# Another order of VectorE's instructions at the head of the cross attention's query loop

## The chip, the cores and the metric

One Trainium2 chip, all 8 cores. Each core computes one half (128 rows) of one of the four sequences; the cores don't exchange anything. The time is the device time of the slowest core, in microseconds. A profile is one profiled execution; its views are of single cores.

## The reference

A decoder layer with three blocks, each followed by a residual add and a layer norm: causal self attention with rotary positions (32 heads of 16), cross attention, and a feed-forward block with two chosen low-rank experts. The change lies in the cross attention, which is, cut to what matters:

```
def rmsnorm(x, w):
    var = mean(x * x, axis=-1)
    return w * (x * rsqrt(var + eps))
q = (x1 @ q_proj_w.T)        # 32 heads of 128: 8 groups of 4 heads
k, v = ctx @ k_proj_w.T, ctx @ v_proj_w.T    # 8 heads of 128, 64 places
q, k = rmsnorm(q, q_norm_w), rmsnorm(k, k_norm_w)
attn = softmax(q @ k.T * scale + mask)
out = (attn @ v) @ o_proj_w.T
x2 = layernorm(x1 + out)
```

## The kernel before, in words

Every engine has its own program, written out by hand in the order in which it is to run; semaphores tie them together. So an instruction that waits holds everything behind it on its engine. Large products are made in three passes: a weight is split into a high part (rounded) and a low part (the rest), the left side too, and high by high, high by low and low by high are added up (PASSES).

The part that matters is the query loop of the cross attention, over 8 groups g of four heads. A chunk g of the query weights is 128x2048 per core, loaded by SyncE's queue into one of seven slots `raw`.

- VectorE makes its high part (`wq_high`, L694, into one of three `high` buffers; for chunk 2 ScalarE does it) and its low part (`wq_low`, L699, in place of the raw values).
- TensorE computes query g in 12 matmuls (`query_passes`, L1120), after `queries_ready(g)` has waited for both parts. In the middle of query i it puts two things: from i = 3 on the turn of the softmax input of group i - 3 (`turn_cross`, L898, waits for `xp_norm`) and the turn of query i - 1 (`turn_queries`, L898). Behind query i it computes the scores of group i - 1 (`cross_scores`, L1151), which for a group above 0 wait until VectorE has read the scores of the group before (`sc_sb`). In rounds 3, 4 and 5 it adds the outputs of groups 0, 1 and 2 (`outputs`, L1174); the others come after the loop.
- ScalarE copies query g out (L378), sums its squares (`query_squares`, L526), copies the turned query out, and takes the exponentials (`cross_exps`, L539). Its order in round i is: turned softmax input i - 3, turned query i - 1, exponentials i - 2, query i, squares i.
- GpSimd takes the power -0.5 of the mean squares (`query_root`, L330), group by group, and after group 0 that of the first layer norm.
- VectorE, beside the two parts of the weights: `query_square(g)` (L776) makes the mean square from ScalarE's sums; `cross_scores(g)` (L784) reads the scores out of PSUM, scaled by GpSimd's root and with the mask added, in four instructions, and waits for TensorE's scores and for the root; `cross_max(g)` (L790); `cross_norm(g)` (L794 and L796) waits for the exponentials, and its result is what `turn_cross(g)` waits for; `cross_low(g)` (L800) is the low part of the turned softmax input.

VectorE's order before, from the end of the first layer norm on: low 2; mean square 0, high 3, low 3; scores 0, maximum 0, mean square 1, high 4, low 4, norm 0; scores 1, maximum 1, low part of softmax 0, mean square 2, high 5, low 5, norm 1, scaled x1; and so on, with high and low of chunk i + 2 in round i.

The last lines that set this order are those of the loop:

```
for i in range(XG):
    if i >= 2:
        cross_scores(i - 2)
        cross_max(i - 2)
    ...
    if HI_SLOTS <= i + 2 < XG:
        wq_high(i + 2)
        wq_low(i + 2)
    if i >= 2:
        cross_norm(i - 2)
```

Of the kernel before, what the change touches and what calls it, by code (L numbers as in the profile page):

```python
# [14 lines left out]
ALU = mybir.AluOpType  # L15
ACT = mybir.ActivationFunctionType
AX = mybir.AxisListType
F32 = mybir.dt.float32
# [7 lines left out]
KC = E // P  # L26
# [5 lines left out]
XH, XG, XD, XS = 32, 8, 128, 64  # L32
# [11 lines left out]
SLOTS, HI_SLOTS = 7, 3  # L44
# [6 lines left out]
def decoder_layer(nc, xT, x, ctxT, mask, wqkv, qkvb, wout, outb, wqT, wkT, wvT, woT, qn, kn,  # L51
                  gateT, baseT, baseb, loraAT, loraB, rope, ident, causal, out):
    with ExitStack() as ctx:
        base_at = 16512

        def at(name, kb, shape, dt):
            return nc.alloc_sbuf_tensor_at(name, shape, dt, offset=base_at + int(kb * KB))
# [7 lines left out]
        raw = [at(f"raw{s}", 8 * s, [P, KC, 512], F32) for s in range(SLOTS)]  # L65
        low = [at(f"low{s}", 8 * s, [P, KC, 512], F32R) for s in range(SLOTS)]
        high = [at(f"high{s}", 56 + 8 * s, [P, KC, 512], F32R) for s in range(HI_SLOTS)]
# [68 lines left out]
        def cols(first, n):  # L136
            return small[:, first:first + n]
# [6 lines left out]
        def xq(g, what):  # L144
            return cols(XQ + 24 * (g % 2) + 4 * what, XR)
# [20 lines left out]
        wq_hi, wq_hi_act, wq_lo, q_mm, qn_sb, q_sq, q_ms, q_r = map(  # L166
            sem, ("wq_hi", "wq_hi_act", "wq_lo", "q_mm", "qn_sb", "q_sq", "q_ms", "q_r"))
# [61 lines left out]
        def key_of(tile, g):  # L229
            return tile[:, g // 4, g % 4]  # L230
# [19 lines left out]
        def wq_high_done(g):  # L250
            if g == WQ_BY_ACT:
                return wq_hi_act, 1
            return wq_hi, g + 1 - (g > WQ_BY_ACT)


        def cross_bank(g):
            return 0 if g == XG - 1 else 4
# [326 lines left out]
        def _(dve):  # L584
            tt = nc.vector.tensor_tensor
# [38 lines left out]
            for half, here in enumerate((d_x, d_x2)):  # L624
                ks = slice(2 * half, 2 * half + 2)
# [62 lines left out]
            def wq_high(g):  # L688
                chunk_here(dve, WQ0 + g)
                if g < HI_SLOTS:  # L690
                    dve.wait_ge(qkv_mm, 5)
                else:
                    dve.wait_ge(q_mm, g - HI_SLOTS + 1)
                nc.vector.tensor_copy(high[g % HI_SLOTS][:], raw[(WQ0 + g) % SLOTS][:]).then_inc(wq_hi, 1)  # L694

            def wq_low(g):
                s = (WQ0 + g) % SLOTS
                dve.wait_ge(*wq_high_done(g))
                tt(low[s][:], raw[s][:], high[g % HI_SLOTS][:].bitcast(F32), ALU.subtract).then_inc(wq_lo, 1)  # L699

            def add_half(n, half, total, product, residual):

# [28 lines left out]
            for u in range(UNITS):  # L731
                if u in TO_ROWS:
                    att_rows(TO_ROWS[u])
                if u == 1:
                    keys_normed()
                other_out(u)
                if u + 2 < UNITS:
                    score_max(u + 2)
                if u == 0:
                    key_means()  # L740
                for p in vw_in(u):
                    vw_low(p)
                if u == UNITS - 2:
                    wq_high(0)
                if u == UNITS - 1:
                    wq_low(0)
# [10 lines left out]
            for half in range(2):  # L757
                dve.wait_ge(x1_hi, half + 1)
                ks = slice(2 * half, 2 * half + 2)
                tt(x1T[1][:, ks], heads(ps[:, X1_BANKS[half], 0:2 * P], 2), x1T[0][:, ks].bitcast(F32), ALU.subtract  # L760
                   ).then_inc(x1_lo, 1)
            vw_low(VW_AFTER[3])
            wq_low(1)
            spread(0, cen1[:])


            dve.wait_ge(ln_ve, 1)
            nc.vector.tensor_scalar(cols(EPS_VE, 1), cols(LN1 + 8, 1), EPS, None, ALU.mult).then_inc(ln_eps, 1)
            wq_low(2)


            def query_square(g):
                dve.wait_ge(q_sq, XR * (g + 1))
                if g == 0:
                    dve.wait_ge(ln_eps, 1)
                nc.vector.tensor_scalar(xq(g, 1), xq(g, 0), 1.0 / XD, cols(EPS_VE, 1), ALU.mult, ALU.add).then_inc(q_ms, 1)  # L776

            def cross_scores(g):
                dve.wait_ge(sc_mm, g + 1)
                dve.wait_ge(q_r, g + 1)  # L780
                if g >= 2:
                    dve.wait_ge(xt_mm, g - 1)
                for j in range(XR):
                    nc.vector.scalar_tensor_tensor(out=xprob[:, g % 2, j], in0=ps[:, cross_bank(g), j * XS:(j + 1) * XS],  # L784
                                                   scalar=cols(XQ + 24 * (g % 2) + 8 + j, 1), in1=maskx[:],
                                                   op0=ALU.mult, op1=ALU.add).then_inc(sc_sb, 1)

            def cross_max(g):
                dve.wait_ge(sc_sb, XR * (g + 1))
                nc.vector.tensor_reduce(xq(g, 3), xprob[:, g % 2], AX.X, ALU.max, negate=True).then_inc(xp_max, 1)  # L790

            def cross_norm(g):
                dve.wait_ge(xp_exp, XR * (g + 1))
                nc.vector.reciprocal(xq(g, 5), xq(g, 4)).then_inc(xp_rec, 1)  # L794
                dve.wait_ge(xp_rec, g + 1)
                tt(xprob[:, g % 2], xprob[:, g % 2], over(xq(g, 5), XS), ALU.mult).then_inc(xp_norm, 1)  # L796

            def cross_low(g):
                dve.wait_ge(xt_hi, g + 1)
                tt(xprobT[1][:, g % XT_SLOTS], heads(ps[:, turn_bank(g), 0:2 * P], 2),  # L800
                   xprobT[0][:, g % XT_SLOTS].bitcast(F32), ALU.subtract).then_inc(xt_lo, 1)

            for i in range(XG):
                if i >= 2:
                    cross_scores(i - 2)
                    cross_max(i - 2)
                if i >= 3:
                    cross_low(i - 3)
                if i >= 1:
                    query_square(i - 1)  # L810
                if HI_SLOTS <= i + 2 < XG:
                    wq_high(i + 2)
                    wq_low(i + 2)
                if i >= 2:
                    cross_norm(i - 2)
                if i == HI_SLOTS:
                    dve.wait_ge(ln_rstd, 1)
                    nc.vector.tensor_scalar(x1[:], cen1[:], cols(LN1 + 9, 1), None, ALU.mult).then_inc(x1_done, 1)
# [75 lines left out]
        def _(pe):  # L894
# [229 lines left out]

            def queries_ready(g):
                pe.wait_ge(*wq_high_done(g))
                pe.wait_ge(wq_lo, g + 1)
                if g >= 2:
                    pe.wait_ge(qn_sb, g - 1)
                    pe.wait_ge(q_sq, XR * (g - 1))  # L1130
# [9 lines left out]
            def cross_scores(g):  # L1140
                pe.wait_ge(qt_sb, g + 1)
                if g == 0:
                    pe.wait_ge(ck_done, 1)
                if g == XG - 1:

                    pe.wait_ge(qn_sb, XG - 1)
                    pe.wait_ge(q_sq, XR * (XG - 1))
                elif g >= 1:
                    pe.wait_ge(sc_sb, XR * g)
                for j in range(XR):  # L1150
                    last = mm(ps[:, cross_bank(g), j * XS:(j + 1) * XS], qTx[:, g % 2, j * P:(j + 1) * P], key_of(kTx, g),  # L1151
                              start=True, stop=True)
                last.then_inc(sc_mm, 1)
# [25 lines left out]
            for i in range(XG):  # L1179
                queries_ready(i)  # L1180
                if i == 0:
                    for half in range(2):
                        pe.wait_ge(x1_hi, half + 1)
                        query_passes(0, PASSES[0:2], (2 * half, 2 * half + 1), half == 0, False)
                    for half in range(2):
                        pe.wait_ge(x1_lo, half + 1)
                        query_passes(0, PASSES[2:], (2 * half, 2 * half + 1), False, half == 1)
                    continue
                query_passes(i, PASSES, (0, 1), True, False)
                if i >= 3:  # L1190
                    turn_cross(i - 3)
                turn_queries(i - 1)
                query_passes(i, PASSES, (2, 3), False, True)
                cross_scores(i - 1)
                if i in OUT_ROUNDS:
                    outputs(OUT_ROUNDS[i])
# [118 lines left out]
```

## Time and profile before

| what | us |
|---|---|
| timed runs, median of 3 | 149.53 (149.24 to 149.62) |
| profiled execution, device time | 149.01 |
| its span on core 7, the slowest | 147.1 |
| TensorE busy in the span (core 7) | 133.3 |
| VectorE busy | 108.1 |
| ScalarE busy | 88.0 |
| GpSimd busy | 27.5 |

Per core, in the profiled execution: the span, and the granted clock of TensorE over 95 to 100 us (1.00 is 2.4 GHz, 0.50 is 1.2 GHz; these are the two levels).

| core | 0 | 1 | 2 | 3 | 4 | 5 | 6 | 7 |
|---|---|---|---|---|---|---|---|---|
| span, us | 145.7 | 145.0 | 146.8 | 144.6 | 146.1 | 146.4 | 146.5 | 147.1 |
| clock 95 to 100 | 1.00 | 1.00 | 1.00 | 1.00 | 0.66 | 1.00 | 0.68 | 0.68 |

Each core's times count from its own first instruction. In a timeline row, the first number is the start, the second the duration (of several merged instructions, the whole stretch), and a bracket at the end gives the engine's idle time before it and the instruction whose end ended it. Durations overlap a little: an instruction starts before the end of an independent one ahead of it, so what an instruction costs its engine is read from start to start.

### The profile page before, as it was taken

How to read it: one execution, taken by the hardware profiler on the slowest of the kernel's cores; microseconds unless marked ns; L12 is line 12 of the kernel's file. 1: busy time of each engine (PE TensorE's matmuls, PEld its weight loads, DVE VectorE, ACT ScalarE, POOL GpSimd, SP SyncE). 2: the span in 40 equal slices, each digit the busy share in tenths (PEclk: the TensorE clock that was granted, in tenths of full speed). 3: DMA queues.
4: the chain of work that ended last, by engine and by line, in shares of the span. 5: the costliest groups of instructions: out<-in, count | busy, mean ns of one | idle time of the engine just before them, and what ended most of it. 6: DMA issues, size and time to landing. Idle time of an engine off the chain costs nothing.

```text
span 147.1 us, 2507 instructions; the slowest of 8 cores (144.6 to 147.1 us)
## 1 busy us (share of the span) xinstructions
PE 133.3 (91%) x841; PEld 90.8 (62%) x841; DVE 108.1 (73%) x217; ACT 88.0 (60%) x301; POOL 27.5 (19%) x29
## 2 busy tenths in 40 slices
PE   6489999999999999999999899769999998998950
PEld 2258878863435444454442587569899887896940
DVE  4299995552238757875799999999799866769761
ACT  3396937564857888689295345736549489631201
POOL 8400062300014000000000009523225112200101
PEclk9959999999999999999999999968999999999996
DMA  3899999999999999999625999870000000000002
GB/s 66 239 336 282 346 336 330 339 356 336 260 210 372 312 361 298 373 330 301 218 118 214 276 283 334 259 281 9 0 0 2 0 4 0 2 0 0 4 0 71
DMA packets 8510, 28.90 MB, mean 196 GB/s; under 512 B 1841, under 2 KB 2993, under 8 KB 5810
## 3 DMA queue, kind: packets, MB, share of 16 engines
q1 hardware_dynamic: 8208, 28.56, 59.9%
q10 hardware_dynamic: 290, 0.19, 0.5%
q8 instruction: 7, 0.11, 0.3%
q14 instruction: 5, 0.04, 0.1%
HBM read 28.48 MB, written 0.26 MB: 195 GB/s over the span
## 4 chain that ended last, share of the span: by engine, by line
PE 62%; DVE 15%; issue 9%; DMA 5%; SPq 3%; ACT 2%; POOLq 1%; POOL 0%; DVEq 0%; ACTq 0%
PE ps L898 15%; PE ps L1043 11%; PE ps L1120 8%; PE ps L1174 7%; DMA raw<-in_wqkv 5%; PE ps L940 5%; DVE low L699 4%; PE ps L1029 3%; PE ps L1151 3%; PE ps L914 3%; PE ps L1060 3%; SPq L278 3%; PE ps L1001 2%; DVE low L591 2%; PE ps L1003 2%
## 5 line engine op out<-in xcount | busy, mean ns | idle before, releaser
L330 POOL TENSOR_TENSOR small<-small 128x4 f32<-128x4 f32 (+1 forms) x12 | 16.9, 1409 | 99.0 <-DVE small L776 66.3
L1120 PE MATMUL ps<-high,x1T 128*128 128x512 f32 x64 | 24.1, 421 | 1.1 <-DVE low L699 0.7
L699 DVE TENSOR_TENSOR low<-raw,high 128x2048 fp32r<-128x2048 f32 x8 | 18.3, 2289 | 0.2
L1043 PE MATMUL ps<-raw,vTx 128*64 128x512 f32 x64 | 17.0, 616 | 0.0
L451 ACT ACTIVATE prob<-ps,small 128x256 f32<-128x256 f32 x32 | 14.7, 482 | 1.3 <-DVE small L655 1.3
L914 PE MATMUL ps<-high,xs 128*128 128x512 f32 x40 | 13.6, 405 | 2.0 <-ACT high L378 2.0
L1120 PEld LDWEIGHTS ps<-high,x1T 128*128 128x128 f32 x64 | 12.6, 197 | 3.9 <-issue 1.7
L662 DVE COPY probT<-ps 128x512 f32<-128x512 f32 x8 | 5.5, 690 | 11.8 <-PE ps L898 11.8
L378 ACT ACTIVATE vw<-ps 128x512 fp32r<-128x512 f32 x16 | 9.6, 608 | 6.2 <-PE ps L1043 6.2
L1174 PE MATMUL ps<-vw,xprobT 128*128 128x256 f32 x96 | 13.2, 288 | 0.0
L1120 PE MATMUL ps<-low,x1T 128*128 128x512 f32 x32 | 13.0, 405 | 0.0
L539 ACT ACTIVATE xprob<-xprob,small 128x64 f32<-128x64 f32 x32 | 10.7, 337 | 2.6 <-DVE small L790 2.6
L1174 PEld LDWEIGHTS ps<-vw,xprobT 128*128 128x128 f32 x96 | 11.9, 190 | 0.1
L898 PEld LDWEIGHTS ps<-identf,prob 128*128 128x128 f32 x64 | 6.8, 140 | 7.6 <-issue 7.6
L655 DVE TENSOR_REDUCE small<-ps 128x4 f32<-128x1024 f32 x8 | 9.7, 1222 | 1.9 <-PE ps L1003 1.6
L674 DVE TENSOR_TENSOR vw<-ps,vw 128x512 fp32r<-128x512 f32 x16 | 10.4, 683 | 0.5 <-ACT vw L378 0.5
L378 ACT ACTIVATE high<-raw 128x512 fp32r<-128x512 f32 (+1 forms) x13 | 9.5, 729 | 1.7 <-DMA raw<-in_wqkv 1.6
L898 PE MATMUL ps<-identf,prob 128*128 128x128 f32 x64 | 10.4, 285 | 0.0
L914 PEld LDWEIGHTS ps<-high,xs 128*128 128x128 f32 x40 | 7.7, 192 | 3.8 <-ACT high L378 2.4
L1151 PEld LDWEIGHTS ps<-kTx,qTx 128*128 128x128 f32 x64 | 8.2, 191 | 1.3 <-issue 0.6
L378 ACT ACTIVATE xprobT<-ps 128x256 fp32r<-128x256 f32 x8 | 3.0, 381 | 9.5 <-PE ps L898 9.5
L914 PE MATMUL ps<-low,xs 128*128 128x512 f32 x20 | 8.3, 416 | 0.4 <-DVE low L591 0.2
(149 smaller groups left out, 264.1 us busy)
## 6 DMA issues: line engine op xcount, KB each, us to landing
raw<-in_woT SPq DMA_DIRECT2D x8, 1024.0 KB, 13.3
raw<-in_wqT SPq DMA_DIRECT2D x8, 1024.0 KB, 7.3
raw<-in_wqkv SPq DMA_DIRECT2D x12, 256.0 KB, 7.8
raw<-in_wvT SPq DMA_DIRECT2D x2, 1024.0 KB, 11.2
raw<-in_wkT SPq DMA_DIRECT2D x2, 1024.0 KB, 15.9
raw<-in_wout SPq DMA_DIRECT2D x1, 1024.0 KB, 11.3
raw<-in_baseT SPq DMA_DIRECT2D x1, 1024.0 KB, 10.9
xraw<-in_xT SPq DMA_DIRECT2D x2, 256.0 KB, 6.2
```

The lines of the kernel that those rows point to most:

```text
L330: return nc.gpsimd.tensor_tensor(dst, src, cols(MHALF, n), ALU.pow)
L378: return nc.scalar.activation(dst, src, ACT.Copy)
L451: nc.scalar.activation(prob[:, u % 2, j], scores_of(u, j), ACT.Exp, bias=negmax_of(u, j), accum_out=cols(DEN + h, 1)).then_inc(p_exp, 1)
L539: nc.scalar.activation(p, p, ACT.Exp, bias=cols(XQ + 24 * (g % 2) + 12 + j, 1), accum_out=cols(XQ + 24 * (g % 2) + 16 + j, 1)).then_inc(xp ...
L674: tt(vw[p][1][:], ps[:, vw_bank(p), :], vw[p][0][:].bitcast(F32), ALU.subtract).then_inc(vw_lo, 1)
L699: tt(low[s][:], raw[s][:], high[g % HI_SLOTS][:].bitcast(F32), ALU.subtract).then_inc(wq_lo, 1)
L898: return nc.tensor.transpose(dst, src, identf[:])
L914: last = mm(ps[:, t, :], xs[a][:, k, own], (high, low)[b][n][:, k], start=False, stop=k == KC - 1 and i == 2)
L1043: last = mm(ps[XS * i:XS * (i + 1), vw_bank(p), :], key_of(vTx, g), raw[(WO0 + g) % SLOTS][:, 2 * (p % 2) + i], start=True, stop=True)
L1120: last = mm(ps[:, g % 2, :], x1T[a][:, k], w[:, k], start=first and n == 0, stop=final and n == len(ks) * len(passes) - 1)
L1151: last = mm(ps[:, cross_bank(g), j * XS:(j + 1) * XS], qTx[:, g % 2, j * P:(j + 1) * P], key_of(kTx, g), start=True, stop=True)
L1174: last = mm(ps[:, OUT_BANKS[half], outs], xprobT[a][:, g % XT_SLOTS, i], vw[2 * g + i][b][:, outs], start=g == i == n == 0, stop=g == XG - ...
```

## The change

VectorE's order at the head of the query loop is rewritten. The low part of chunk 2 is made in two halves (contraction blocks 0 and 1, then 2 and 3), with the mean square of group 0 between them. The scores and the maximum of group 0 and the mean square of group 1 come ahead of low 3, and norm 0 comes right after it, ahead of high 4 and low 4. From round 3 on the order is as before. To count the halves, `wq_lo` now rises by 4 for a whole chunk, and TensorE waits for 4 (g + 1).

```diff
-            def wq_low(g):
+            def wq_low(g, ks=slice(0, KC)):
                 s = (WQ0 + g) % SLOTS
                 dve.wait_ge(*wq_high_done(g))
-                tt(low[s][:], raw[s][:], high[g % HI_SLOTS][:].bitcast(F32), ALU.subtract).then_inc(wq_lo, 1)
+                tt(low[s][:, ks], raw[s][:, ks], high[g % HI_SLOTS][:, ks].bitcast(F32), ALU.subtract
+                   ).then_inc(wq_lo, ks.stop - ks.start)
...
-            wq_low(2)
+            wq_low(2, slice(0, 2))
...
-            for i in range(XG):
-                if i >= 2:
-                    cross_scores(i - 2)
-                    cross_max(i - 2)
+            query_square(0)
+            wq_low(2, slice(2, KC))
+            wq_high(3)
+            for i in range(2, XG):
+                cross_scores(i - 2)
+                cross_max(i - 2)
                 if i >= 3:
                     cross_low(i - 3)
-                if i >= 1:
-                    query_square(i - 1)
-                if HI_SLOTS <= i + 2 < XG:
+                query_square(i - 1)
+                if i == 2:
+                    wq_low(3)
+                    cross_norm(0)
+                if i + 2 < XG:
                     wq_high(i + 2)
                     wq_low(i + 2)
-                if i >= 2:
+                if i >= 3:
                     cross_norm(i - 2)
...
-                pe.wait_ge(wq_lo, g + 1)
+                pe.wait_ge(wq_lo, KC * (g + 1))
```

VectorE's order after the change, to be set against the one above: low 2 first half, mean square 0, low 2 second half, high 3; scores 0, maximum 0, mean square 1, low 3, norm 0, high 4, low 4; scores 1, maximum 1, and on as before. The diff above is whole but for the lines that stay.

## Rows read from the trace of the kernel before

**Rows 1.** Timeline of core 7, TensorE: start us, us, what, idle before and its releaser
```profile
88.57 0.48 PE L1120 MATMUL ps<-high,x1T 128*128 128x512 f32 x1
...
92.24 1.08 PE L1151 MATMUL ps<-kTx,qTx 128*128 128x64 f32 x8 [0.20 <-DVE xprob L784]
...
96.75 0.68 PE L898 MATMUL ps<-identf,xprob 128*128 128x128 f32 x2 [2.00 <-DVE xprob L796]
```

**Rows 2.** Timeline of core 7, VectorE
```profile
85.45 2.28 DVE L699 TENSOR_TENSOR low<-raw,high 128x2048 fp32r<-128x2048 f32 x1
87.65 0.23 DVE L776 TENSOR_SCALAR small<-small 128x4 f32<-128x4 f32 x1
87.78 1.22 DVE L694 CAST high<-raw 128x2048 fp32r<-128x2048 f32 x1
89.03 2.29 DVE L699 TENSOR_TENSOR low<-raw,high 128x2048 fp32r<-128x2048 f32 x1
91.25 0.85 DVE L784 SCALAR_TENSOR_TENSOR xprob<-ps,small,maskx 128x64 f32<-128x64 f32 x4
...
92.60 1.22 DVE L694 CAST high<-raw 128x2048 fp32r<-128x2048 f32 x1
...
96.06 0.17 DVE L794 RECIPROCAL small<-small 128x4 f32<-128x4 f32 x1
...
96.61 0.85 DVE L784 SCALAR_TENSOR_TENSOR xprob<-ps,small,maskx 128x64 f32<-128x64 f32 x4
```

**Rows 3.** Timeline of core 2, TensorE
```profile
97.64 0.44 PE L898 MATMUL ps<-identf,xprob 128*128 128x128 f32 x2 [1.98 <-DVE xprob L796]
...
109.43 0.44 PE L898 MATMUL ps<-identf,xprob 128*128 128x128 f32 x2
```

**Rows 4.** Timeline of core 2, VectorE
```profile
108.95 0.43 DVE L796 TENSOR_TENSOR xprob<-xprob,small 128x256 f32<-128x256 f32 x1
...
118.04 0.18 DVE L794 RECIPROCAL small<-small 128x4 f32<-128x4 f32 x1 [1.28 <-ACT xprob L539]
```

**Rows 5.** Windows, core 7, then core 6 (window, us, busy by engine, granted clock, DMA)
```profile
95.00:100.00 5.00, 3.25 (x11) 2.87 (x12) 4.90 (x12) 2.59 (x14) 1.47 (x1) 0.68 0.67 259
...
19.00:25.00 6.00, 4.47 (x28) 3.89 (x29) 4.43 (x10) 3.62 (x7) 2.26 (x3) 1.00 1.01 347
```

**Rows 6.** Timelines of core 7, then core 2, VectorE: first add, second layer norm
```profile
133.63 0.42 DVE L704 SCALAR_TENSOR_TENSOR sum<-ps,x 128x256 f32<-128x256 f32 x1
...
133.20 0.42 DVE L704 SCALAR_TENSOR_TENSOR sum<-ps,x 128x256 f32<-128x256 f32 x1
```

**Rows 7.** Spans and clocks of the cores
```profile
core 2: 146.8 us, clock 0.981
```

**Rows 8.** Costliest groups of the page, VectorE
```profile
L674 DVE TENSOR_TENSOR vw<-ps,vw 128x512 fp32r<-128x512 f32 x16 | 10.4, 683 | 0.5 <-ACT vw L378 0.5
```

**Rows 9.** Timeline of core 7, ScalarE
```profile
85.19 0.23 ACT L526 ACTIVATION_READ_ACCUMULATOR squares<-ps 128x1 f32 x1
...
90.68 0.60 ACT L378 ACTIVATE qTx<-ps 128x512 f32<-128x512 f32 x1 [1.09 <-PE ps L898]
92.59 0.35 ACT L539 ACTIVATE xprob<-xprob,small 128x64 f32<-128x64 f32 x1 [1.31 <-DVE small L790]
...
93.84 0.19 ACT L539 ACTIVATION_READ_ACCUMULATOR xprob<-xprob,small 128x1 f32 x1
```

**Rows 10.** Timeline of core 7, GpSimd
```profile
87.95 1.93 POOL L330 TENSOR_TENSOR small<-small 128x4 f32<-128x4 f32 x1 [42.18 <-DVE small L776]
...
117.15 1.01 POOL L330 TENSOR_TENSOR small<-small 128x4 f32<-128x4 f32 x1 [3.84 <-DVE small L776]
```

**Rows 11.** Timelines of core 7, early: GpSimd, then VectorE
```profile
19.92 0.71 POOL L349 CAST stk<-causf 128x32 fp32r<-128x32 f32 x1
...
19.61 0.92 DVE L607 TENSOR_TENSOR rot<-rot,turned_cos 128x512 f32<-128x512 f32 x1
20.45 1.29 DVE L591 TENSOR_TENSOR low<-raw,high 128x512 fp32r<-128x512 f32 x2
```

## The prediction

> **What bounds the kernel now.** I read the waits of TensorE first. On core 7, the slowest, TensorE is idle for 2.00 us just before 96.75, waiting for VectorE's L796, the normalised softmax input of group 0 [rows 1]. That is the wait that the change aims at, and all eight cores show it. The other wait of these rows is 0.20 us before the scores of group 1, for VectorE's L784.
>
> Then I asked what VectorE did meanwhile. In its own rows it is never idle there: from 85.45 to 96.61 each instruction starts when the one before lets it [rows 2]. It does the low part of chunk 2, the mean square of group 0, high and low of chunk 3, scores, maximum and mean square, high and low of chunk 4, and only then L796. So the 2 us of TensorE are a symptom. Does VectorE stay the bound behind them? Core 2 answers: its VectorE has no idle time at all from 84 us until the 1.28 us before 118.04, and its TensorE, after the stall that ends at 97.64, is held by L796 again at 109.43, 0.06 us after VectorE finished that instruction (108.95 + 0.43 = 109.38) [rows 3, 4]. Between these points core 2 goes at VectorE's pace, whoever waits where. An order that only swaps VectorE's instructions can't bring 109.43 nearer.
>
> Core 7 differs by its clock. Over 95 to 100 its granted clock is 0.68 on average, a stretch at 1.2 GHz among 2.4 GHz, that begins where TensorE comes back from the 2 us of idleness [rows 5]. By the table of the cores, 4, 6 and 7 have this slow stretch, the other five keep 1.00. Its price is read from the turn of group 0 to the first add of the second layer norm: 133.63 - 96.75 = 36.88 us on core 7, 133.20 - 97.64 = 35.56 on core 2, so 1.32 us [rows 1, 3, 6]. Core 2 still has a span of 146.8 against 147.1, because it reached this stage nearly 0.9 us later (97.64 against 96.75) [rows 7].
>
> **The change, part by part.** No arithmetic goes away; one subtraction of 128x2048 becomes two of 128x1024. I walk core 7's VectorE through the new order.
> - The split. 128x512 takes 0.683 us [rows 8], 128x2048 2.28 us [rows 2]; a straight line between them gives 1.22 us for 128x1024. Instructions that don't depend on each other start about 0.08 us before the last one ends (2.28 long, next start after 2.20) [rows 2], so a half costs 1.14 us and the split 2 x 1.14 - 2.20 = 0.08 us.
> - The mean square of group 0 starts at 85.45 + 1.14 = 86.59 instead of 87.65. ScalarE's squares are finished at 85.42 [rows 9], so it doesn't wait. It costs 0.13 us wherever it stands. The second half runs from 86.72 to 87.94, and query 2 wants it at 88.57 [rows 1]: covered, with 0.6 us to spare.
> - High 3 is at 87.86. What follows it now (the scores of group 0) doesn't need it, so 1.14 us pass instead of the 1.25 to the dependent L699 [rows 2]: 0.11 us saved. VectorE reaches the scores at 89.00, where it was 91.25.
> - **The new wait.** The scores need GpSimd's root of group 0. Its start follows the mean square and goes from 87.95 to about 86.89. The root takes 1.93 us beside a cast, 1.01 us where VectorE runs no wide operation [rows 10]. The 1.93 us ended 0.88 us behind the cast that ran from 87.78 to 89.00, and I read it so: the root gets its operands when the wide operation ends, and is done 0.88 us later. Now it starts beside the second half, which ends at 87.94, so it would be done at 88.82, before 89.00: wait 0. But the cast of high 3 starts right at that half's end and may keep it out until 89.08: done at 89.96, VectorE at 90.02, wait 1.0. Between them stand the early rows: a GpSimd cast that alone takes 0.35 us took 0.71 us and ended at 20.63, which is 0.10 us after VectorE's L607 ended (20.53), though VectorE's next two-operand subtraction had started at 20.45 [rows 11]. GpSimd gets in between two wide operations. Not shown is whether it can also write its result while a cast runs; if not, it ends just behind 89.08, a wait of 0.2. I take 0.15 us, ends 0 and 1.0.
> - Scores, maximum and mean square 1 take 92.60 - 91.25 = 1.35 us [rows 2] and end at 90.50; low 3 takes until 92.71. ScalarE starts the exponentials at 91.18 (some 0.5 after the start of its copy at 90.68) and needs 94.03 - 92.59 = 1.44 us: 92.62 [rows 9], so the normalisation finds them ready, with 0.1 us of margin; without the wait for the root it would itself wait some 0.05. It takes 96.61 - 96.06 = 0.55 us, and then high and low of chunk 4 take 96.06 - 92.60 = 3.46 us [rows 2]. VectorE starts the scores of group 1 at 92.71 + 0.55 + 3.46 = 96.72, before it was 96.61. **Net: 0.11 us later**, and so for all behind it on a core that VectorE paces.
> - TensorE. The scores of group 1 no longer wait, so they start at 92.24 - 0.20 = 92.04 and query 3, about 0.8 behind, could start at 92.8, where its low part is just done (92.71 and the 0.08 of overlap); say 92.9. The turn of group 0 stands half a query behind, at about 94.4 instead of 96.75, and its wait is gone. But the next scores stand where the last ones stood in their round (92.04 - 88.57 = 3.47 behind the query's start [rows 1]), at about 96.4. They need VectorE's scores of group 1, done at 96.72 + 0.85 = 97.57: idle for some 1.2 us. The rest of the old idleness comes back at the turn of group 1, behind low 5. The stall is late work moved, not removed: one of 2.0 us becomes about 0.1, 1.2 and 1.0.
> - The slow clock. Clock fell on three of eight cores behind 1.98 to 2.00 us of idleness. Near 1.2 us stands core 6 at 19 to 25 us, with 6.00 - 4.47 = 1.53 us of idleness and the clock at 1.00 throughout [rows 5]. So I take it that the clock stays up, and cores 4, 6 and 7 get their 1.32 us back.
>
> The Trainium skill (SBUF — State Buffer, section Who interferes with whom) says that GpSimd shares a pair of ports with VectorE, that a VectorE instruction with two SBUF inputs or in a two-port mode holds it, and that the second to issue blocks fully. The early rows agree that each blocks the other: L607 there took 0.92 us. Taken strictly, with cast behind subtraction, it makes the 1.0 us end of the wait; that is rival B.
>
> **Sum.** Core 2: 146.8 + 0.1 = 146.9. Core 7: 147.1 - 1.3 + 0.1 = 145.9. The slowest of the profiled execution becomes core 2, 0.2 us below core 7: 149.01 - 0.2 = 148.8. The median of the timed runs, 149.53, stands 0.52 above that execution. Which core is late at this stage and which loses the clock seem to be separate draws; a late core that also loses it would stand at 146.8 + 1.3 = 148.1, 1.0 above core 7's 147.1, so an excess of half a microsecond is easily such a run. The changed kernel can't have it. I give it 0.1 us of the 0.52 and forecast 148.9 us, 0.4% below the median. A difference of 0.3% (0.45 us) is about what a measurement of this kernel can tell from none.
>
> **Rivals.**
> A. Clock falls all the same, behind the new idleness of 1.2 us or of 1.0. For it: nothing shows 1.2 us to be safe in this stage. Then only the 0.1 us of VectorE counts, 149.5 to 149.7. Chance 0.2.
> B. Slower: the root stays out until the cast of high 3 ends. All cores wait 1.0 us at 89.00. It decides as soon as the root ends behind 89.0. Core 2: 146.8 + 1.0 = 147.8, that is 149.01 + 0.7 = 149.7 in the profiled execution, up to 150.0 with the slower draws. Against it: [rows 11]. Chance 0.13.
> C. TensorE, not VectorE, is the bound, and the 2.00 and 0.20 us are both gained: 149.5 - 2.2 = 147.3. Against it: core 2's VectorE without idle time to 116.8 and TensorE held at 109.43. Chance 0.05.
> D. The mechanism as forecast, but the draws of lateness hide the clock's share, since the slowest core is mostly one that never lost it: 149.1 to 149.5. Chance 0.15.
> The forecast case keeps 0.47, with 148.3 to 149.1.
>
> **Numbers.** Faster than by 0.3% (below 149.08): nearly all of the forecast case and C, 0.5. Within: A, D and a little of the first, 0.36. Slower: most of B, 0.14. The range takes in the forecast case, A, D and most of B: 148.2 to 149.9.
>
> **What would show it.** Right: TensorE's 2 us before the first turn gone, VectorE's scores of group 1 within 0.2 us of their old distance from low 2 (11.16 us, [rows 2]), a TensorE wait of about 1.2 us for L784 in its place, VectorE still without idle time to about 117 us, granted clock 1.00 from 90 to 130 on all cores, and all cores alike from low 2 to the second layer norm. Wrong: VectorE idle before the first L784 for GpSimd (B); clock below 1 behind the new waits (A); the turn of group 2 more than 0.5 us nearer on cores with a full clock (C).

## The result, and the profile after

The changed kernel takes 149.18 us in the median of 20 runs, the kernel before 149.67 us in 20 runs beside it. The ratio is 0.9964, with a 95% interval of 0.9949 to 0.9978: faster by 0.4%. Disturbed runs, up to 163 us in both kernels, are left out of the ratio, but not of the medians. The profiled execution took 148.77 us, of which 147.0 is the span of core 3.

Four cores of that execution (us from the first to the last instruction, mean granted clock). Before, cores 4, 6 and 7 lost clock in the stretch that matters here:

```profile
core 3: 147.0 us, clock 0.999
core 4: 145.7 us, clock 0.999
...
core 6: 146.3 us, clock 0.994
core 7: 145.6 us, clock 0.990
```

Core 3 is the slowest now. The windows of it (busy time by engine, granted clock, DMA) show the clock at 1.00 in the stretch where core 7 had 0.68 [rows 5]; by windows of all cores it is 1.00 from 30 to 130 us on all eight:

```profile
95.00:100.00 5.00, 3.76 (x26) 3.10 (x25) 4.86 (x10) 2.01 (x9) 0.87 (x2) 1.00 0.87 247
100.00:105.00 5.00, 4.05 (x26) 3.32 (x26) 4.83 (x10) 2.85 (x14) 1.40 (x1) 1.00 0.14 57
```

The timeline of core 3, TensorE, answers to [rows 1, 3]:

```profile
85.23 0.47 PE L1125 MATMUL ps<-high,x1T 128*128 128x512 f32 x1 [0.72 <-DVE low L699]
...
92.63 1.00 PE L1156 MATMUL ps<-kTx,qTx 128*128 128x64 f32 x8
93.74 0.47 PE L1125 MATMUL ps<-high,x1T 128*128 128x512 f32 x1
...
95.20 0.38 PE L903 MATMUL ps<-identf,xprob 128*128 128x128 f32 x2
...
98.63 1.08 PE L1156 MATMUL ps<-kTx,qTx 128*128 128x64 f32 x8 [1.24 <-DVE xprob L785]
...
103.53 0.44 PE L903 MATMUL ps<-identf,xprob 128*128 128x128 f32 x2 [0.95 <-DVE xprob L797]
...
109.70 0.44 PE L903 MATMUL ps<-identf,xprob 128*128 128x128 f32 x2 [0.19 <-DVE xprob L797]
```

The 2.00 us ahead of the turn of group 0 are gone: the scores of group 1 (92.63) and query 3 (93.74) follow without a wait that the view shows, and the turn of group 0 is at 95.20. In their place stand 1.24 us before the scores of group 2 (98.63), which have to wait until VectorE has read those of group 1, 0.95 before the turn of group 1 and 0.19 before that of group 2. The sum is 2.38 us, more than the 2.20 of before. What is gone is the single long wait.

The timeline of core 3, VectorE, answers to [rows 2, 4]:

```profile
86.21 1.23 DVE L699 TENSOR_TENSOR low<-raw,high 128x1024 fp32r<-128x1024 f32 x1
87.35 0.22 DVE L777 TENSOR_SCALAR small<-small 128x4 f32<-128x4 f32 x1
87.48 1.22 DVE L699 TENSOR_TENSOR low<-raw,high 128x1024 fp32r<-128x1024 f32 x1
88.62 1.22 DVE L694 CAST high<-raw 128x2048 fp32r<-128x2048 f32 x1
89.99 0.86 DVE L785 SCALAR_TENSOR_TENSOR xprob<-ps,small,maskx 128x64 f32<-128x64 f32 x4 [0.16 <-POOL small L330]
...
91.35 2.29 DVE L699 TENSOR_TENSOR low<-raw,high 128x2048 fp32r<-128x2048 f32 x1
...
93.76 0.43 DVE L797 TENSOR_TENSOR xprob<-xprob,small 128x256 f32<-128x256 f32 x1
94.10 1.22 DVE L694 CAST high<-raw 128x2048 fp32r<-128x2048 f32 x1
95.42 2.29 DVE L699 TENSOR_TENSOR low<-raw,high 128x2048 fp32r<-128x2048 f32 x1
97.63 0.85 DVE L785 SCALAR_TENSOR_TENSOR xprob<-ps,small,maskx 128x64 f32<-128x64 f32 x4
...
105.47 1.22 DVE L694 CAST high<-raw 128x2048 fp32r<-128x2048 f32 x1
106.80 2.29 DVE L699 TENSOR_TENSOR low<-raw,high 128x2048 fp32r<-128x2048 f32 x1
...
118.32 0.18 DVE L795 RECIPROCAL small<-small 128x4 f32<-128x4 f32 x1 [1.22 <-ACT xprob L539]
```

The reader is to see four things. The two halves of low 2 stand around the mean square (87.35). The scores (89.99) wait 0.16 us for GpSimd. Behind a cast the low part starts 1.32 or 1.33 us later (94.10 to 95.42, 105.47 to 106.80), where it was 1.25 [rows 2]. And from 89.99 to 118.32 there is no other wait: VectorE has as little idle time as before.

GpSimd's roots of groups 0 and 1 on core 3 (the first row is from a window that ends before the next operation, in which it stands alone):

```profile
87.65 2.22 POOL L330 TENSOR_TENSOR small<-small 128x4 f32<-128x4 f32 x1 [41.15 <-DVE small L777]
```

```profile
91.52 3.83 POOL L330 TENSOR_TENSOR small<-small 128x4 f32<-128x4 f32 x1 [1.28 <-DVE small L777]
99.49 1.91 POOL L330 TENSOR_TENSOR small<-small 128x4 f32<-128x4 f32 x1 [4.13 <-DVE small L777]
```

The root of group 0 ended at 89.87, 0.03 us behind the cast of high 3 (88.62 + 1.22 = 89.84), and the scores started at 89.99. That is 1.37 us after the start of that cast, where 1.14 would have done without a wait: from start to start the wait costs 0.23 us, more than the 0.16 in its bracket, since an instruction that has to wait doesn't overlap the one ahead of it.

One stretch serves to compare all kernels, and is called the stage from here on: from the first matmul of query 1 (the row with the wait of 0.72, of 0.69 to 0.73 elsewhere) to the first add of the second layer norm. Before it takes 47.84 us on core 0 (84.38 to 132.22), whose clock stays at 1.00, and 133.63 - 84.48 = 49.15 us on core 7, whose clock falls. After it takes 133.49 - 85.23 = 48.26 us on core 3. So the change costs a core with a full clock 0.42 us, and gives a core that lost the clock 0.89.

### The profile page after: what moved, and what is told of

Its sections match the earlier page's. It is cut to its first block, busy times and chain, and to the rows that moved or that the text cites. A ratio compares the mean times of both kernels' runs of the same rounds, so it can differ in the third digit from the quotient of the medians.

```text
span 147.0 us, 2517 instructions; the slowest of 8 cores (145.6 to 147.0 us)
## 1 busy us (share of the span) xinstructions
PE 133.7 (91%) x841; PEld 90.6 (62%) x841; DVE 107.7 (73%) x218; ACT 87.8 (60%) x301; POOL 28.0 (19%) x29
## 4 chain that ended last, share of the span: by engine, by line
PE 62%; DVE 17%; issue 9%; DMA 4%; POOL 2%; ACT 2%; POOLq 1%; SPq 0%; DVEq 0%; ACTq 0%
PE ps L903 14%; PE ps L1048 11%; PE ps L919 11%; DVE low L699 6%; PE ps L945 5%; PE ps L1179 5%; DMA raw<-in_wqkv 4%; PE ps L1125 4%; PE ps L1034 3%; PE ps L1065 3%; DVE high L694 2%; PE ps L1006 2%; DVE xprob L785 2%; POOL small L330 2%; PE ps L1156 2%
## 5 line engine op out<-in xcount | busy, mean ns | idle before, releaser
L330 POOL TENSOR_TENSOR small<-small 128x4 f32<-128x4 f32 (+1 forms) x12 | 17.6, 1494 | 97.3 <-DVE small L777 64.7
L1125 PE MATMUL ps<-high,x1T 128*128 128x512 f32 x64 | 23.4, 408 | 1.2 <-DVE low L699 0.7
L699 DVE TENSOR_TENSOR low<-raw,high 128x2048 fp32r<-128x2048 f32 (+1 forms) x9 | 18.5, 2051 | 0.4
L919 PE MATMUL ps<-high,xs 128*128 128x512 f32 x40 | 14.3, 424 | 1.6 <-ACT high L378 1.6
L1125 PEld LDWEIGHTS ps<-high,x1T 128*128 128x128 f32 x64 | 12.0, 188 | 4.0 <-issue 1.9
L1125 PE MATMUL ps<-low,x1T 128*128 128x512 f32 x32 | 12.5, 392 | 0.0
L1156 PE MATMUL ps<-kTx,qTx 128*128 128x64 f32 x64 | 8.2, 271 | 1.2 <-DVE xprob L785 1.2
L694 DVE CAST high<-raw 128x2048 fp32r<-128x2048 f32 x7 | 8.5, 1220 | 0.0
```

The lines of the kernel that those rows point to most:

```text
L330: return nc.gpsimd.tensor_tensor(dst, src, cols(MHALF, n), ALU.pow)
L699: tt(low[s][:, ks], raw[s][:, ks], high[g % HI_SLOTS][:, ks].bitcast(F32), ALU.subtract).then_inc(wq_lo, ks.stop - ks.start)
L919: last = mm(ps[:, t, :], xs[a][:, k, own], (high, low)[b][n][:, k], start=False, stop=k == KC - 1 and i == 2)
L1125: last = mm(ps[:, g % 2, :], x1T[a][:, k], w[:, k], start=first and n == 0, stop=final and n == len(ks) * len(passes) - 1)
```

## The experiments

Stages are those of core 0. In the profiled executions of all ten experiments the clock is at 1.00 from 80 to 130 us, on all eight cores.

**1. Only the clock: fillers in the old order (e1_fill, e6_fill3).** The kernel before, with 8 or 3 matmuls without use put into TensorE's idle time ahead of the turn of group 0:

```diff
+                if i == 3:
+                    for _ in range(FILL):
+                        mm(ps[:, OUT_BANKS[0], :], x1T[0][:, 0], x1T[0][:].rearrange("p k t -> p (k t)"),
+                           start=True, stop=True)
                 if i >= 3:
                     turn_cross(i - 3)
```

> The kernel before, with eight extra 128x512 matmuls (about 0.23 us each, 1.8 us in all, result unused) on TensorE just ahead of the turn of group 0; VectorE's order is the old one. Theory (the gain is the clock's alone, VectorE's way is not shorter): TensorE's idleness of 1.98 us there shrinks to about 0.2 us, the granted clock stays at 1.00 from 90 to 130 us on all cores, from the turn of group 0 to the first add of the second layer norm every core takes 35.56 us, and the time falls by 0.4% to 0.7%, since the 0.3 to 0.4 us by which the changed kernel's VectorE is slower are not paid. Rival (the new order itself brings the gain): no clock or order of VectorE is needed, time as before within 0.3%.

> The kernel before with three extra matmuls ahead of the turn of group 0, where e1_fill has eight: about 1.3 us of idleness are left there, as much as the longest wait of the changed kernel (1.24 us). Theory (1.98 us are enough for the clock to fall on some cores, 1.3 us are not): clock 1.00 on all eight cores, ratio 0.993 to 0.997, as e1_fill. Rival (the length hardly matters, any wait there loses the clock on some cores, and the changed kernel was spared for another reason): 0.65 to 0.7 over 95 to 100 us on one to three cores, ratio 0.998 to 1.001.

With 8 fillers the ratio was 0.9951 (0.9934 to 0.9969), with 3 it was 0.9956 (0.9912 to 0.9999). The timelines of core 0, TensorE, with 8 and then with 3:

```profile
93.76 1.98 PE L1192 MATMUL ps<-x1T 128*128 128x512 f32 x8
95.91 0.44 PE L898 MATMUL ps<-identf,xprob 128*128 128x128 f32 x2 [0.17 <-DVE xprob L796]
```

```profile
95.26 0.86 PE L1192 MATMUL ps<-x1T 128*128 128x512 f32 x3
97.40 0.44 PE L898 MATMUL ps<-identf,xprob 128*128 128x128 f32 x2 [1.28 <-DVE xprob L796]
```

No instruction of VectorE moved, and the stage kept its 47.84 and 47.81 us. All that the fillers can change is how long TensorE is idle: 0.17 or 1.28 us instead of 1.98. The clock then stayed at 1.00 on all eight cores, and that alone is worth at least as much as the whole change. So the gain of the change is the clock's. The timed runs agree: over all cores of the runs that these ratios rest on, the mean granted clock was 0.981 in the kernel before and 0.987 with 8 fillers, 0.983 and 0.989 beside 3, and the mean span of a core fell from 146.93 to 146.40 us and from 146.48 to 145.90. The second run also answers what rival A asked: 1.28 us of idleness at this place leaves the clock up.

**2. The counter (e2_one).** The changed kernel, with the counter of the low parts rising by 1 per instruction instead of by the number of its slices (4):

```diff
-                   ).then_inc(wq_lo, ks.stop - ks.start)
+                part.then_inc(wq_lo, 1)
...
-                pe.wait_ge(wq_lo, KC * (g + 1))
+                pe.wait_ge(wq_lo, g + 1 + (g >= 2))
```

> The changed kernel, but the counter of low parts rises by one for each instruction, not by 4 for a chunk. In the changed kernel every low part that follows its own high part starts 1.32 us after it, before it was 1.25 us. Theory (the increment by four costs that 0.07 to 0.08 us): 1.25 us again, from the first matmul of query 1 to the turn of group 2 24.25 us instead of 24.47, ratio to the kernel before about 0.995. Rival (it is the place of the code, or the slice): 1.32 us stays, 24.47 us.

The ratio to before is 0.9976 (0.9949 to 1.0003) where about 0.995 was expected; it can't tell this kernel from the changed one, but the trace can. The timelines of core 0, TensorE and then VectorE:

```profile
85.70 0.47 PE L1125 MATMUL ps<-high,x1T 128*128 128x512 f32 x1 [0.69 <-DVE low L699]
...
109.93 0.44 PE L903 MATMUL ps<-identf,xprob 128*128 128x128 f32 x2
```

```profile
94.54 1.22 DVE L694 CAST high<-raw 128x2048 fp32r<-128x2048 f32 x1
95.80 2.29 DVE L699 TENSOR_TENSOR low<-raw,high 128x2048 fp32r<-128x2048 f32 x1
...
99.69 1.22 DVE L694 CAST high<-raw 128x2048 fp32r<-128x2048 f32 x1
100.94 2.29 DVE L699 TENSOR_TENSOR low<-raw,high 128x2048 fp32r<-128x2048 f32 x1
```

The low parts follow their casts after 1.26 and 1.25 us again. Query 1 to the turn of group 2 takes 109.93 - 85.70 = 24.23 us, where the changed kernel takes 109.70 - 85.23 = 24.47, and the stage 48.00 instead of 48.26. The rise by 4 costs 0.07 to 0.08 us for each pair of cast and low part. Why an increment of 4 should delay the instruction that carries it isn't shown, only that it goes with it.

**3. Without the split (e3_nosplit).** The changed kernel, low 2 in one piece ahead of the mean square:

```diff
-            wq_low(2, slice(0, 2))
+            wq_low(2)
...
             query_square(0)
-            wq_low(2, slice(2, KC))
             wq_high(3)
```

> The changed kernel with the low part of chunk 2 in one piece, then mean square 0, high 3, scores 0. Theory (GpSimd's root is kept out by the wide operations and ends 0.88 us behind the cast that it starts beside): VectorE waits about 1.0 us for the root ahead of the first scores, where the changed kernel waits 0.16, and all behind it is about 0.65 us later; ratio to the kernel before 0.999 to 1.003. Rival (the split buys nothing, the root gets in as soon as it is asked): wait below 0.2 us, 0.1 us faster than the changed kernel, ratio 0.995 to 0.996.

The ratio is 1.0018 (0.9992 to 1.0044), and the stage takes 49.20 us. The timelines of core 0, VectorE and then GpSimd:

```profile
85.53 2.29 DVE L699 TENSOR_TENSOR low<-raw,high 128x2048 fp32r<-128x2048 f32 x1
...
87.87 1.22 DVE L694 CAST high<-raw 128x2048 fp32r<-128x2048 f32 x1
90.09 0.86 DVE L785 SCALAR_TENSOR_TENSOR xprob<-ps,small,maskx 128x64 f32<-128x64 f32 x4 [1.00 <-POOL small L330]
```

```profile
88.04 2.45 POOL L330 TENSOR_TENSOR small<-small 128x4 f32<-128x4 f32 x2 [40.90 <-DVE small L777]
```

Here the root starts at 88.04, inside the cast of high 3 that runs from 87.87, and VectorE waits 1.00 us. That is the size of rival B, but it is met where the root starts beside that cast. About 0.65 us of delay were expected, and it was 0.94 over the stage: 0.78 stand between query 1 and the scores of group 0 (5.54 instead of 4.76 us) and last up to the turn of group 2; the other 0.16 come behind that turn, and I haven't followed them. So the split of low 2, at a price of 0.08, is what keeps this wait at 0.16.

**4. Less work for VectorE (e4_act5).** e2_one with the high part of chunk 5 made by ScalarE:

```diff
-        WQ_BY_ACT = 2
+        WQ_BY_ACT = (2, 5)
...
+                if i + 2 == WQ_BY_ACT[1]:
+                    chunk_here(act, WQ0 + i + 2)
+                    act.wait_ge(q_mm, i + 2 - HI_SLOTS + 1)
+                    copy(high[(i + 2) % HI_SLOTS][:], raw[(WQ0 + i + 2) % SLOTS][:]).then_inc(wq_hi_act, 1)
...
-                    wq_high(i + 2)
+                    if i + 2 not in WQ_BY_ACT:
+                        wq_high(i + 2)
```

> As e2_one, and the high part of chunk 5 is made by ScalarE (between the turned query 2 and the exponentials of group 1, where ScalarE waits 2.3 us), not by VectorE. Theory (VectorE's uninterrupted row of work is the bound up to the turn of group 2): VectorE is 1.25 us earlier from chunk 5 on, TensorE's waits of 0.95 us at the turn of group 1 and 0.19 us at that of group 2 go away, and the time falls by another 0.9 to 1.2 us, ratio to the kernel before 0.986 to 0.990. Rival (TensorE or ScalarE is as late there): ratio 0.994 to 0.997, as e2_one.

The ratio is 0.9891 (0.9841 to 0.9941), and the stage 46.98 us: 1.02 less than e2_one's 48.00 for 1.25 us of work taken from VectorE. TensorE's wait at the turn of group 1 is gone; a wait for VectorE is still left at the turn of group 2, 0.17 us. The turn of group 2 comes 23.20 us behind query 1, 1.03 us nearer than in e2_one (24.23). This is the direct test that VectorE sets the pace from chunk 4 to that turn.

**5. The changed kernel again (e5_after).** Nothing was edited.

> The changed kernel once more, beside the others of this call. Both theories: ratio to the kernel before 0.995 to 0.998, VectorE's wait for GpSimd 0.16 us, TensorE's two waits 1.24 and 0.95 us, clock 1.00 from 80 to 130 us.

The ratio is 0.9995 (0.9959 to 1.0031), outside the expected 0.995 to 0.998. The waits were those of the first profile (1.22, 0.95, 0.19 for TensorE, 0.16 for VectorE) and the stage 48.26 again. So the mechanism repeats to the hundredth, while the ratio, with runs from 148.69 to 150.87, neither repeats nor excludes a gain of 0.4%: how late a core comes into the stage (core 5 started query 1 at 87.23 here, core 3 at 85.23 there) counts for more than the effect. The mean span of a core was 146.47 us against 146.48 in the kernel before: that fits 0.89 us gained on the cores that would have lost the clock and 0.42 us lost on the others.

The trace of core 5 shows what made it late, long before the stage. Its timeline, TensorE, and its window:

```profile
22.30 0.50 PE L919 MATMUL ps<-low,xs 128*128 128x512 f32 x1 [2.02 <-DVE low L591]
```

```profile
20.00:30.00 10.00, 7.99 (x38) 6.56 (x37) 5.78 (x12) 4.28 (x8) 4.31 (x4) 0.83 1.01 332
```

Core 3, behind a wait of 1.78 us, had 0.83 in this window too and started query 1 at 86.57. The other six cores, with waits of at most 1.62 us, kept 1.00 and started it between 83.39 and 85.06. So a part of the lateness goes with a loss of clock at another place, behind a wait that the change doesn't touch.

**6. Another order (e7_round, e8_round_act, e9_round_low, e10_round_act_low).** e7_round is e2_one with each low part a round later, behind the maximum of the scores; e8_round_act has e4_act5's edit as well. e9 and e10 are the same two with the low part of the softmax input put ahead again. This is e9's order against the changed kernel, without the counter's edit, which is e2_one's:

```diff
                 cross_scores(i - 2)
                 cross_max(i - 2)
+                if i == 2:
+                    query_square(1)
+                if i >= 3:
+                    cross_low(i - 3)
+                if i + 1 < XG:
+                    wq_low(i + 1)
                 if i >= 3:
-                    cross_low(i - 3)
-                query_square(i - 1)
-                if i == 2:
-                    wq_low(3)
-                    cross_norm(0)
+                    query_square(i - 1)
+                cross_norm(i - 2)
                 if i + 2 < XG:
                     wq_high(i + 2)
-                    wq_low(i + 2)
-                if i >= 3:
-                    cross_norm(i - 2)
```

> As e2_one, and from round 3 on VectorE makes the low part of chunk i + 1 in round i, behind the scores and the maximum of group i - 2, then mean square, low part of the softmax input and norm, and the high part of chunk i + 2 last. Theory (TensorE waits because VectorE makes weights a round too early, ahead of what the softmax needs): TensorE's waits of 1.16 and 0.88 us go away, VectorE becomes the bound only at query 7 (about 0.7 us), 1.2 to 1.5 us faster than e2_one, ratio 0.985 to 0.990. Rival (VectorE's total work is the bound whatever its order): TensorE waits as long in sum, ratio 0.994 to 0.998.

> e7_round with the high part of chunk 5 made by ScalarE. Theory: the 0.7 us at query 7 go away too, about 2.0 us faster than e2_one and 1.2 faster than e4_act5, ratio 0.980 to 0.985. Rival (ScalarE's 1.90 us delay the exponentials of group 1, whose norm TensorE then waits for): a wait of 0.3 to 1 us at the turn of group 1, ratio as e7_round.

> e7_round with the low part of the softmax input (which the outputs of the group before wait for) put ahead of the weights' low part again. VectorE's work is the same. Theory (VectorE, which had no wait but 0.31 us in e7, is still the bound): TensorE's 1.27 us before the outputs of group 0 goes, but the time comes back as a wait for the weights or the scores, and the stage from query 1 to the first add of the second layer norm stays within 0.3 us of e7's 46.90; ratio 0.987 to 0.992. Rival (that wait of TensorE was on the path): stage at 45.6 to 46.2, ratio 0.980 to 0.985.

> e8_round_act with the same edit. There VectorE has 1.2 us less to do up to the turn of group 2 and had waits of 0.36 and 0.51 us for the exponentials, so it isn't the bound throughout. Theory (the 1.26 us of TensorE before the outputs of group 0 are what took e8's missing 0.7 us): the wait goes, the stage falls from e8's 46.66 to 45.5 to 46.0 us, ratio 0.979 to 0.985. Rival (ScalarE, which takes the high part of chunk 5 ahead of the exponentials, is what holds all three): VectorE's waits for xprob stay at 0.3 to 0.6 us and the stage stays at 46.4 to 46.8.

| | ratio | 95% | runs in it | stage, us |
|---|---|---|---|---|
| e7_round | 0.9897 | 0.9856 to 0.9937 | 6 | 46.90 |
| e8_round_act | 0.9872 | 0.9806 to 0.9937 | 3 | 46.66 |
| e9_round_low | 0.9869 | 0.9847 to 0.9892 | 4 | 46.84 |
| e10_round_act_low | 0.9869 | 0.9837 to 0.9900 | 5 | 46.15 |

The timelines of core 0, TensorE, of e7, e9 and e10:

```profile
97.96 1.70 PE L1178 MATMUL ps<-vw,xprobT 128*128 128x256 f32 x12 [1.27 <-DVE xprobT L801]
```

```profile
85.36 0.47 PE L1125 MATMUL ps<-high,x1T 128*128 128x512 f32 x1 [0.72 <-DVE low L699]
...
97.35 1.00 PE L1156 MATMUL ps<-kTx,qTx 128*128 128x64 f32 x8
...
103.11 1.00 PE L1156 MATMUL ps<-kTx,qTx 128*128 128x64 f32 x8
...
106.96 0.38 PE L903 MATMUL ps<-identf,xprob 128*128 128x128 f32 x2
...
109.01 1.00 PE L1156 MATMUL ps<-kTx,qTx 128*128 128x64 f32 x8
...
114.81 1.00 PE L1156 MATMUL ps<-kTx,qTx 128*128 128x64 f32 x8
117.10 0.47 PE L1125 MATMUL ps<-high,x1T 128*128 128x512 f32 x1 [1.29 <-issue]
```

```profile
84.37 0.47 PE L1129 MATMUL ps<-high,x1T 128*128 128x512 f32 x1 [0.72 <-DVE low L703]
...
96.34 1.00 PE L1160 MATMUL ps<-kTx,qTx 128*128 128x64 f32 x8
...
102.10 1.00 PE L1160 MATMUL ps<-kTx,qTx 128*128 128x64 f32 x8
...
107.85 1.00 PE L1160 MATMUL ps<-kTx,qTx 128*128 128x64 f32 x8
...
113.61 1.00 PE L1160 MATMUL ps<-kTx,qTx 128*128 128x64 f32 x8
115.41 0.47 PE L1129 MATMUL ps<-high,x1T 128*128 128x512 f32 x1 [0.81 <-issue]
```

In e7 the two waits of the changed kernel are gone and another has come, of 1.27 us, for the low part of the softmax input, which I had put last; the stage is still 1.10 us shorter than e2_one's, a little short of the expected 1.2 to 1.5, and its rival (TensorE waits as long in sum) fell. The turn of group 2 comes 23.15 us behind query 1, 1.08 us nearer than in e2_one, with no work taken from VectorE.

e8 missed its ratio and its stage: 1.34 us less than e2_one, where about 2.0 was expected. TensorE's wait of 1.26 us for the outputs is still there, and VectorE waits 0.36 and 0.51 us for the exponentials; the wait of the rival, at the turn of group 1, didn't come.

In e9 that wait is gone too, and TensorE has none from query 1 to 117.10. The turn of group 2 comes 106.96 - 85.36 = 21.60 us behind query 1. Yet the stage is only 0.06 us shorter than e7's. The 1.29 us at 117.10 are where the time came back. The trace names no releaser, but VectorE's low part ahead of it ends 0.10 us earlier, at 114.72 + 2.28 = 117.00:

```profile
114.72 2.28 DVE L699 TENSOR_TENSOR low<-raw,high 128x2048 fp32r<-128x2048 f32 x1
```

VectorE shows no wait between the one ahead of 90.11 and the next, ahead of 118.31. So VectorE is the bound in e9 as the theory had it; the ratio of 0.9869 lies just below the expected 0.987.

e10 lies between its two cases. One of VectorE's two waits for the exponentials is gone, one of 0.35 us stays, and the stage fell by 0.51 us, short of the 0.7 to 1.2 that the theory wanted and outside the rival's range. The expected ratio was missed, as it was in e8. Its rows show a new limit: the scores are 5.76, 5.75 and 5.76 us apart (96.34, 102.10, 107.85, 113.61) with no wait between them, which is TensorE's own pace. In e9 the distances are 5.76, 5.90 and 5.80. Behind them VectorE holds TensorE once more: 0.81 us before 115.41, 0.10 us after a low part ended (113.03 + 2.28 = 115.31). What e10 gains in the stage over e9 doesn't show in the ratio; whether ScalarE's extra 1.90 us cost it elsewhere wasn't tried. e9 and e10 have the smallest ratios, 1.3% below the kernel before, but from few runs, and the intervals of e4, e7 and e8 overlap theirs; only the stages tell these kernels apart. e9 does it with an order and the counter's rise by 1 alone.

## Why the prediction was right, and where it missed

- **The bound.** That VectorE paces the stage up to the turn of group 2, so that the 2 us of TensorE are a symptom, held: they came back as 1.24, 0.95 and 0.19 (forecast 0.1, 1.2 and 1.0), and e4, which takes work from VectorE, brought that turn nearer. Rival C, in which the waits would be gained, fell. One sentence went too far: that an order that only swaps VectorE's instructions can't bring that turn nearer. It holds for this order, which leaves the same instructions ahead of the turn. e7 and e9 put weights that aren't needed yet behind it, and the turn comes 23.15 and 21.60 us behind query 1, where it was 24.06 before (core 2) and 24.47 after the change.
- **The clock.** That it stays up held on all eight cores, in two profiled executions, and e1 and e6 show without any other edit that this is the whole gain. The ground for it was thin: one wait on one core in another part of the kernel. The window showed 1.53 us of that wait, which was 1.71 us long, and in other executions the clock fell behind waits of 1.78 us and more at that same place (last section). What is shown for this stage is e6's 1.28 us. The loss is told by the stage: 49.15 against 47.84 us in the kernel before, 1.31 where 1.32 was taken. Rival A fell.
- **The wait for the root.** The middle case fits: operands at the gap between the two wide operations, the result held until just behind the cast, 0.16 us of wait for the 0.15 taken. The rows show only the end of the root; what it did when is a reading of them. The Trainium skill (SBUF — State Buffer, Who interferes with whom) says that VectorE and GpSimd share ports and that the second to issue blocks fully. In e3 the root does wait for the cast beside which it starts. But in the changed kernel the cast of high 3 (88.62) starts 0.97 us after the root (87.65), isn't lengthened (1.22 us), and the root ends 0.03 us behind it. By the rule in its strict form either the cast would have waited for the root, or the root would have got in only behind the cast and ended 0.88 us later, as in the prediction's upper end; here the measurement decides, and it was neither. Rival B fell, but only thanks to the split.
- **The step that failed: the net delay of VectorE.** The forecast was 0.11 us; it was 0.41 at the turn of group 2 (24.47 against core 2's 24.06) and 0.42 over the stage. The missed term is the counter. The prediction gave it no term, and it costs 0.07 to 0.08 us at each of three pairs up to that turn, 0.24 as e2 measured. With a rise by 1 the delay was 0.17, so 0.06 of it lies in the other terms; they are about what the wait for the root costs more from start to start (0.23) than the 0.15 taken. The prediction's own test showed it: VectorE's scores of group 1 were to stay within 0.2 us of their old distance from low 2 (11.16 us), and stood 97.63 - 86.21 = 11.42 us behind it, 0.26 more.
- **The early queries.** TensorE's first small wait was put at 0.1 us with query 3 at 0.8 or 0.9 behind the scores. It came 93.74 - 92.63 = 1.11 behind them, 0.10 us after low 3 ended (91.35 + 2.29 = 93.64). That is the delay of VectorE again, by the wait for the root and the split, and it isn't on the path, since the wait at 98.63 absorbs it.
- **From a core to the median.** The profiled execution was forecast at 148.8 and took 148.77. The median is 149.18 where 148.9 was said. The 0.28 us are about what the stage was mis-sized by (0.42 - 0.11 = 0.31). That the profiled execution was met to 0.03 us is luck: the stage was 0.31 us off, but core 3 started query 1 at 85.23, a little earlier than core 2 did before (85.37), and the device time was 1.77 us above the longest span and not 1.91. Also, I had let the excess of the median over the profiled execution shrink from 0.52 to 0.1, and it was 0.41; how much of that is the draw of that one execution can't be told from one profile. The median lies in the stated range, but just above what the forecast case had (148.3 to 149.1). Rival D, lateness that hides the clock's share, gave 149.1 to 149.5, and the median lies in its range: it is part of the truth. The repeat in e5 says the same.

## What to carry to other kernels

When TensorE waits for VectorE, look at VectorE's own rows first: if it has no idle time, an order that leaves the same work ahead of the point where TensorE waits can only move the wait. The order can still be worth something by cutting one long wait into short ones, if the granted clock falls behind the long one, and a few matmuls without use in the gap test that in one run (here they were worth at least as much as the whole change). Then look for who needs which result first: putting each low part a round later was worth 1.1 us of the stage, where the order of this change cost 0.16 (48.00 against 47.84, both with a rise by 1). And count what a diff does to its semaphores too: on the engine that is the bound a larger increment cost 0.24 us here.

## What the runs showed of the hardware that I had not expected

- A VectorE subtraction that raises its semaphore by 4 starts 1.32 us after its cast; with a rise by 1 it is 1.25 to 1.26 us.
- A GpSimd operation on 128x4 elements took 2.22 us (87.65 to 89.87) beside two wide operations of VectorE, and the next one 3.83 us (91.52 to 95.35), from inside one subtraction to the end of the cast behind the next gap (94.10 + 1.22 = 95.32). Both ended 0.03 us behind a cast, though VectorE had changed from one operation to another in between. A root that starts inside a cast ends inside the subtraction behind it and isn't held until that one's end: from 99.49 it took 1.91 us, to 101.40, beside a subtraction that ran from 100.64 to 102.93. The root of 3.83 us did no harm only because nobody needed it before 97.63.
- The clock fell on three of eight cores behind idle times of 1.98, 1.99 and 2.00 us, and stayed up on five others behind 1.98 us, in the same execution. Behind the waits of 1.31 us or less in this stage it never fell, in any profiled execution here. The early stretch shows the same without an experiment. In the twelve profiled executions, 96 cores in all, TensorE's longest wait between 18 and 26 us was at most 1.76 us on 82 cores, and all of them had the clock at 1.00 over 20 to 30 us; it was 1.78 to 2.27 us on 14, and 7 of these had 0.83. What tells these seven, or the three of the stage, from the others stays open.
